# A two-layer macaron block on 8 cores: sigmoid and root of the gated recurrence leave VectorE, expert 0 is copied whole by ScalarE, and the order of the work is set anew

## The chip, the cores and the metric

One Trainium2 chip runs the same program on its 8 cores; each core takes 2 of the 16 sequences, and the cores don't exchange data. The metric is the device time of the slowest core in microseconds (us). Engines are named as in the profile: PE is TensorE (PEld its weight loads), DVE is VectorE, ACT is ScalarE, POOL is GpSimd, SP is SyncE, which issues the DMAs.

## The reference, cut to what matters

Six stages follow one another: feed-forward, a mixer with attention, feed-forward, a mixture of experts (MoE), a gated recurrence (called GLA in the kernel), the MoE again. What the change touches is the GLA, the MoE and the places where the other stages lie beside them.

```python
# gated recurrence (GLA): 16 heads of size 8
def step(S, inp):
    q_t, k_t, v_t, gk_t = inp
    S = jnp.exp(gk_t)[..., None] * S + k_t[..., None] * v_t[..., None, :]
    return (S, jnp.einsum('bhdv,bhd->bhv', S, q_t) * SCALE)
...
o = o * jax.lax.rsqrt(jnp.mean(o * o, axis=-1, keepdims=True) + EPS) * g_norm_w
g = x @ Wg
o = o * (g * jax.nn.sigmoid(g))
o = o @ Wo
# mixture of experts (MoE): 8 heads of size 64, 8 experts, one chosen for each token and head
gates = jax.nn.sigmoid((x @ w_gate)...)
gm = one_hot(argmax(gates)) * gates
values = jnp.einsum('bhne,ehdk,bnd->bhnk', gm, value_experts, x)
attn = softmax(where(causal_mask, min, q k^T * SCALE))
out = jnp.einsum('bhij,bhjk->bhik', attn, values)
out = jnp.einsum('bhne,ehkd,bhnk->bhnd', gm, output_experts, out).sum(heads)
# the block; LN is the layer norm, T = 256 tokens, 128 channels
x = x + 0.5 * ffn0(LN(x)); x = x + mixer(LN(x)); x = x + 0.5 * ffn0(LN(x))
x = x + 0.5 * moe(LN(x));  x = x + gla(LN(x));   x = x + 0.5 * moe(LN(x))
```

## The kernel before

A core works on its two sequences A and B (n = 0, 1), each two tiles of 128 tokens. After the first feed-forward and mixer, the rest is four **runs** of the MoE: run 0 for A and run 1 for B in the first MoE, runs 2 and 3 for A and B in the second. Beside each run another stage is laid: beside run 0 the end of B's mixer with its feed-forward, beside run 1 the GLA of A, beside run 2 the GLA of B, beside run 3 nothing.

Each engine's instructions stand in an order written out by hand. A stage is a generator that yields a slot number before each of its steps; a run calls `beside.until(slot)` (the stage beside it) and `following.until(slot)` (the front of the next run: layer norm, logits, q and k projection) as it goes, and the tables `GLA_AT`, `END_AT`, `FFN_AT` and `FRONT_AT` hold the slots of each step on each engine (in run 0 less a base of 100). An engine executes strictly in that order and stops at each semaphore wait. The slots of a run are: 1 to 8 head h of the scores, 9 to 16 the transposes of the probabilities, 17 after the weighing, 18 to 33 the 16 output steps.

What a run does, with the names used below:

- **Value step j** (16 of them, `expert_values`, L1117 to L1119): PE computes for one tile and one expert the values of all heads, into one of two banks. j = 0, 1 are the two tiles for expert 0.
- **Select j** (L1281): DVE copies from that bank into `mixer_vaug` the heads whose token chose the expert (copy_predicated under `onehot`). A value step waits for the select two before it.
- **Scores and softmax**: PE L1100/L1102, DVE L1293 (row maximum), ACT L1214 (exp), PE L1143 (transpose), ACT L1223.
- **Weigh** (L1156): PE, probabilities by values; it needs all selects. Its result o is multiplied by coefficients on DVE (L1318, two halves, tile `mixer_probs`), **o half 0 and 1** below.
- **Pick g** (L1326, DVE, 16 per run, tiles `all_turned_place` and `moe_picked`, three buffers): o under the masks of two experts; **output step g** (L1170, PE): times the output weights, into one bank. Pick g waits for output step g-3, and o half 1 stands ahead of pick 2.
- At the end DVE adds the bank to x (L1331), and the next layer norm can start.

The GLA beside a run: layer norm, projections, the four chunks of outer product (L465) and scan (L476) on DVE, the products with q on POOL (L485, two halves), the sum over rows on PE (L495, two halves), transposes (L1407), squares on ACT (L1454), their mean on DVE (`gla_ms`, L1505/L1507), the root, the normed o on DVE (L1510, tile `mixer_on`), the product with the gate on POOL (L1484), transposes (L1412) and projection (L1417) on PE, and DVE adds to x (L1514). The root is Ln and Exp on ACT (`root_guess`, L207/L208) with one Newton step on DVE (`refine_root`, L213 to L215). The gate's sigmoid is Exp on ACT (L1448), 1 added on POOL (L1473), and a reciprocal on DVE (L1502, 128x256).

The mixer's end (run 0): transposes L869, normalisation on DVE L901/L904, transposes L879, projection L886, DVE adds to x (L910); then the feed-forward: layer norm (L164 to L183, with its root on POOL, L174, a pow of two columns), transposes L198, matmul L354, DVE adds to x (L389). The front of the next run: layer norm on DVE and POOL, transposes L198, copies on ACT (L1021/L1022), the low part on POOL (L1041), logits (L994) and projections (L973 to L975) on PE.

Of the kernel before, what the change touches and what calls it, by code (L numbers as in the profile page):

```python
# [19 lines left out]
ALU = mybir.AluOpType  # L20
# [42 lines left out]
GLA_AT = {"tensor": (3, 5, 6, 7, 8, 9, 11, 12, 14, 17, 18, 22, 23), "scalar": (3, 3, 5, 6, 6, 7, 12, 20, 20, 27, 30),  # L63
          "pool": (2, 8, 13, 13, 14, 14, 14), "vector": (0, 1, 6, 8, 10, 12, 13, 16, 20, 22, 24)}
# [392 lines left out]
def outer_and_scan(dve, s, v_bank, v_bias, n, chunk):  # L457
# [745 lines left out]
def moe_scalar(act, k, s, r, beside, following):  # L1203
# [67 lines left out]
def moe_vector(dve, chain, k, s, r, beside, following):  # L1271
# [3 lines left out]
    def select(j):  # L1275
# [3 lines left out]
        if j >= TILES:  # L1279
            dve.wait_ge(s.selected, of(r, j - TILES + 1, SEL))  # L1280
# [58 lines left out]
def gla_stage(nc, k):  # L1339
# [425 lines left out]
```

## Time and profile before

| what | value |
|---|---|
| time, median of 3 runs | 297.28 us (296.82 to 298.05) |
| the profiled execution: its time | 296.38 us |
| its span on the slowest core (core 1) | 294.6 us |
| spans of the other cores | 290.0 to 294.5 us |
| busy on core 1: PE, DVE, ACT, POOL | 89%, 72%, 42%, 19% |

The profiled execution took 1.8 us more than the span of its slowest core, and the median of the three runs lies 0.9 us above the profiled execution. Times in the rows are from the start of a core's span. A row of the timeline gives start, duration, engine, line, operation, the tile written and the tiles read, the shapes, how many instructions of that group, and, in brackets, how long the engine had been idle before it and what ended that. The trace counts two passes for one fp32 matmul, so an output step of 4 matmuls is a row of x8.

### The profile page before, as it was taken

How to read it: one execution, taken by the hardware profiler on the slowest of the kernel's cores; microseconds unless marked ns; L12 is line 12 of the kernel's file. 1: busy time of each engine (PE TensorE's matmuls, PEld its weight loads, DVE VectorE, ACT ScalarE, POOL GpSimd, SP SyncE). 2: the span in 40 equal slices, each digit the busy share in tenths (PEclk: the TensorE clock that was granted, in tenths of full speed). 3: DMA queues.
4: the chain of work that ended last, by engine and by line, in shares of the span. 5: the costliest groups of instructions: out<-in, count | busy, mean ns of one | idle time of the engine just before them, and what ended most of it. 6: DMA issues, size and time to landing. Idle time of an engine off the chain costs nothing.

```text
span 294.6 us, 5158 instructions; the slowest of 8 cores (290.0 to 294.6 us)
## 1 busy us (share of the span) xinstructions
PE 262.6 (89%) x1933; PEld 198.7 (67%) x1933; DVE 213.0 (72%) x532; ACT 124.7 (42%) x356; POOL 56.9 (19%) x57
## 2 busy tenths in 40 slices
PE   8878799998799998789999788799987969999896
PEld 6556576447655566789767457796764759867696
DVE  2648978938396547575869987579698966797683
ACT  2154365832578971013378411215971104377000
POOL 5222005991100000120000441200035121000000
PEclk9999999999999999699999999999998999999999
DMA  7994000000009320000191200005702000066200
GB/s 170 321 334 174 0 2 0 3 0 2 0 4 200 88 75 0 2 0 2 22 238 33 72 2 2 0 0 129 164 5 72 0 0 2 23 163 140 57 2 18
DMA packets 7433, 18.57 MB, mean 63 GB/s; under 512 B 944, under 2 KB 4464, under 8 KB 7152
## 3 DMA queue, kind: packets, MB, share of 16 engines
q1 hardware_dynamic: 7408, 18.24, 23.7%
q8 instruction: 15, 0.25, 0.4%
q14 instruction: 10, 0.08, 0.1%
HBM read 17.81 MB, written 0.43 MB: 62 GB/s over the span
## 4 chain that ended last, share of the span: by engine, by line
PE 51%; DVE 27%; issue 7%; POOL 6%; ACT 5%; DMA 3%; POOLq 0%; SPq 0%; DVEq 0%; ACTq 0%
PE bank L1170 14%; DVE all_states L476 5%; PE bank L191 4%; PE bank L1117 4%; PE bank L809 3%; DVE mixer_vaug L1281 3%; PE bank L1119 3%; PE bank L1118 3%; DVE all_turned_place L1326 2%; PE bank L793 2%; DVE all_norm L183 2%; POOL all_rstd L174 2%; PE bank L1102 2%; PE bank L1100 2%; POOL all_prod L485 2%
## 5 line engine op out<-in xcount | busy, mean ns | idle before, releaser
L1281 DVE COPY_PREDICATED mixer_vaug<-moe_onehot,bank 128x512 f32<-128x512 uint32 x64 | 45.1, 728 | 15.9 <-PE bank L1119 15.7
L1170 PE MATMUL bank<-all_pack_moe_o,all_turned_place 128*128 128x128 f32 x352 | 46.8, 283 | 4.3 <-DVE all_turned_place L1326 4.0
L1170 PEld LDWEIGHTS bank<-all_pack_moe_o,all_turned_place 128*128 128x128 f32 x352 | 43.4, 197 | 6.3 <-issue 3.5
L191 PE MATMUL bank<-all_clock_rows 128*128 128x256 bf16 x275 | 38.5, 288 | 1.1 <-POOL all_clock_rows L239 1.1
L1326 DVE TENSOR_TENSOR all_turned_place<-moe_masks,mixer_probs 128x512 f32<-128x512 bf16 x44 | 30.7, 716 | 12.1 <-PE bank L1170 11.9
L1117 PE MATMUL bank<-all_experts_high,moe_n_high 128*128 128x512 f32 x64 | 30.7, 480 | 4.2 <-DVE mixer_vaug L1281 4.1
L191 PEld LDWEIGHTS bank<-all_clock_rows 128*128 128x128 bf16 x275 | 26.8, 103 | 9.6 <-issue 2.9
L1214 ACT ACTIVATE mixer_probs<-mixer_probs,moe_minus_max 128x128 f32<-128x128 f32 x64 | 28.3, 444 | 5.9 <-DVE moe_minus_max L1293 5.8
L476 DVE TENSOR_TENSOR_SCAN all_states<-all_decay,all_states 128x256 f32<-128x256 f32 x32 | 27.5, 899 | 0.0
L1223 ACT ACTIVATE all_turned_place<-bank,moe_top_gate 128x256 f32<-128x256 f32 x64 | 23.2, 418 | 10.0 <-PE bank L1143 9.8
L174 POOL TENSOR_TENSOR all_rstd<-all_var_eps,all_minus_half 128x2 f32<-128x2 f32 x12 | 8.8, 731 | 90.9 <-DVE all_var_eps L169 90.7
L1119 PE MATMUL bank<-all_experts_high,moe_n_low 128*128 128x512 f32 x64 | 25.5, 398 | 0.0
L1118 PE MATMUL bank<-all_low_moe_v,moe_n_high 128*128 128x512 f32 x64 | 25.2, 394 | 0.0
L1170 PE MATMUL bank<-all_pack_moe_o,moe_picked 128*128 128x128 f32 x160 | 22.5, 286 | 1.7 <-DVE moe_picked L1326 1.4
L1170 PEld LDWEIGHTS bank<-all_pack_moe_o,moe_picked 128*128 128x128 f32 x160 | 20.3, 199 | 2.6 <-DVE moe_picked L1326 2.6
L1117 PEld LDWEIGHTS bank<-all_experts_high,moe_n_high 128*128 128x128 f32 x64 | 12.0, 188 | 13.2 <-DVE mixer_vaug L1281 9.9
L485 POOL TENSOR_TENSOR all_prod<-all_states,all_qT 128x1024 f32<-128x1024 f32 x6 | 14.2, 2373 | 30.3 <-DVE all_states L476 30.3
L1293 DVE CUSTOM_DVE_ANT_0 mixer_probs<-bank,all_pack_moe_masks 128x128 f32<-128x128 f32 x64 | 19.0, 355 | 1.0 <-PE bank L1102 0.6
L1326 DVE TENSOR_TENSOR moe_picked<-moe_masks,mixer_probs 128x512 f32<-128x512 bf16 x20 | 15.0, 751 | 2.3 <-PE bank L1170 1.6
L1143 PE MATMUL bank<-all_pack_ffn,mixer_probs 128*128 128x128 f32 x96 | 16.2, 278 | 0.2
L1143 PEld LDWEIGHTS bank<-all_pack_ffn,mixer_probs 128*128 128x128 f32 x96 | 11.4, 140 | 5.7 <-ACT all_turned_place L1223 2.7
L1119 PEld LDWEIGHTS bank<-all_experts_high,moe_n_low 128*128 128x128 f32 x64 | 12.1, 189 | 2.8
(212 smaller groups left out, 440.4 us busy)
## 6 DMA issues: line engine op xcount, KB each, us to landing
moe_masks<-masks_out SPq DMA_DIRECT2D x32, 256.0 KB, 6.2
all_pack_moe_v<-in_moe_v SPq DMA_DIRECT2D x1, 2048.0 KB, 16.7
all_pack_moe_o<-in_moe_o SPq DMA_DIRECT2D x1, 2048.0 KB, 22.4
moe_coefs<-coefs_out SPq DMA_DIRECT2D x8, 256.0 KB, 4.1
all_pack_mix_back<-in_mix_back SPq DMA_DIRECT2D x1, 640.0 KB, 8.9
all_pack_moe_front<-in_moe_front SPq DMA_DIRECT2D x1, 608.0 KB, 11.2
all_pack_mix_front<-in_mix_front SPq DMA_DIRECT2D x1, 581.5 KB, 7.0
all_pack_gla<-in_gla SPq DMA_DIRECT2D x1, 520.5 KB, 22.9
```

The lines of the kernel that those rows point to most:

```text
L191: pe.matmul(k.bank[bank][:, T:2 * T], k.clock_rows[:, 0:P], k.clock_rows[:], start=fresh, stop=True, skip_group_check=True)
L476: dve.tensor_tensor_scan(s.M[:, e, :], s.decay[:, n, :], s.kv[:, e, :], 0.0, ALU.mult, ALU.add).then_inc(s.scan_done, 1)
L485: eng.tensor_tensor(s.prod[:, e, :], s.M[:, e, :], s.qT[:, n, :].unsqueeze(1).broadcast_to([P, D // 2, T]), ALU.mult).then_inc(s.prod_read ...
L1117: pe.matmul(out, high, k.experts_high[:, e, :], start=True, stop=False)
L1118: pe.matmul(out, high, k.experts_low[:, e, :], start=False, stop=False)
L1119: pe.matmul(out, low, k.experts_high[:, e, :], start=False, stop=True).then_inc(s.experts_ready, 1)
L1143: ins = pe.transpose(s_banks[h % 2][:, b * P:(b + 1) * P], s.probs[:, h, b * P:(b + 1) * P], w["ident"])
L1170: ins = pe.matmul(acc[:, t * C:(t + 1) * C], s.picked[g % 3][:, j, t * P:(t + 1) * P], w["moe_o"][:, p, e + j, :], start=(g == 0 and j == ...
L1214: ins = act.activation(s.probs[:, h, at], s.probs[:, h, at], ACT.Exp, scale=-1.0, bias=s.minus_max[:, h, t:t + 1], accum_out=s.sums[:, t * ...
L1223: ins = act.activation(s.probsT[:, h, at], s_banks[h % 2][:, at], ACT.Copy, scale=s.top_gate[:, t * EH + h:t * EH + h + 1])
L1281: dve.copy_predicated(s.values[:, t, :, :], s.onehot[:, t, :, e:e + 1].bitcast(U32).broadcast_to([P, EH, EK]), e_banks[j % 2][:, :].rearra ...
L1326: dve.tensor_tensor(s.picked[g % 3], s.masks[:, p, e:e + 2, :], s.oT[:, p, :].unsqueeze(1).broadcast_to([P, 2, T]), ALU.mult).then_inc(s.p ...
```

## The change

Four things change, and the tables with them.

1. GLA, sigmoid: ACT computes Exp, then Ln(1 + .), then Exp of the negative, in four instructions with the copy of the gate (slot 17). POOL's addition of 1 and DVE's reciprocal are gone.
2. GLA, root: POOL raises `ms` to the power -1/2 in one instruction of 32 columns (`minus_half` is widened from 2 to 32 columns). ACT's Ln and Exp and DVE's Newton step are gone.
3. GLA, outer product: one DVE instruction of 128x512 for each chunk where there were two of 128x256; the first scan of a chunk now waits for the whole.
4. MoE, runs 1 to 3: ACT copies the banks of value steps 0 and 1 whole into `values`, ahead of the softmax; selects 0 and 1 are gone, and selects 2 and 3 wait for the copies. Run 0 keeps them.

```diff
-GLA_AT = {"tensor": (3, 5, 6, 7, 8, 9, 11, 12, 14, 17, 18, 22, 23), "scalar": (3, 3, 5, 6, 6, 7, 12, 20, 20, 27, 30),
-          "pool": (2, 8, 13, 13, 14, 14, 14), "vector": (0, 1, 6, 8, 10, 12, 13, 16, 20, 22, 24)}
+GLA_AT = {"tensor": (3, 5, 6, 7, 8, 9, 11, 12, 14, 16, 17, 22, 23), "scalar": (3, 3, 5, 6, 6, 7, 17, 17, 20, 27),
+          "pool": (2, 8, 13, 13, 17, 17, 20, 21), "vector": (0, 1, 6, 8, 10, 12, 13, 20, 21, 25)}
...
-END_AT = {"tensor": (115, 116, 117), "scalar": (116,), "vector": (115, 118)}
-FFN_AT = {"tensor": (120, 121), "scalar": (120,), "pool": (118, 119), "vector": (118, 119, 124)}
-FRONT_AT = {"tensor": (25, 26, 26, 27), "scalar": (31, 32, 32, 32), "pool": (20, 20), "vector": (25, 25, 30, 32, 33)}
+END_AT = {"tensor": (114, 115, 116), "scalar": (115,), "vector": (114, 116)}
+FFN_AT = {"tensor": (119, 120), "scalar": (119,), "pool": (116, 118), "vector": (116, 118, 123)}
+FRONT_AT = {"tensor": (26, 27, 27, 28), "scalar": (31, 32, 32, 32), "pool": (25, 25), "vector": (25, 26, 31, 32, 33)}
...
-    for e in (2 * chunk, 2 * chunk + 1):
-        v = v_bank[:, (e % 2) * T:(e % 2 + 1) * T]
-        if v_bias is None:
-            ins = dve.tensor_tensor(s.kv[:, e, :], v, s.kT[:, n, :], ALU.mult)
-        else:
-            ins = dve.scalar_tensor_tensor(s.kv[:, e, :], v, v_bias[:, e:e + 1], s.kT[:, n, :], ALU.add, ALU.mult)
-        ins.then_inc(s.kv_done, 1)
+    if v_bias is None:
+        dve.tensor_tensor(s.kv[:, 2 * chunk:2 * chunk + 2, :], v_bank[:, :].rearrange("p (e t) -> p e t", t=T),
+                          s.kT[:, n, :].unsqueeze(1).broadcast_to([P, 2, T]), ALU.mult).then_inc(s.kv_done, 2)
+    else:
...
+    if r:
+        for j in range(TILES):
+            act.wait_ge(s.experts_ready, of(r, j + 1, SEL))
+            act.activation(s.values[:, j, :, :].rearrange("p h e -> p (h e)"), k.bank[E_BANKS[j % 2]][:, :],
+                           ACT.Copy).then_inc(s.selected, 1)
...
-        if j >= TILES:
+        if r and j < 2 * TILES:
+            dve.wait_ge(s.selected, of(r, TILES, SEL))
+        elif j >= TILES:
...
-            select(h)
+            if r == 0 or h >= TILES:
+                select(h)
...
-    act.activation(s.gate[:], x[:, 0:TILES * C], ACT.Copy)
-    act.activation(s.gate_exp[:], x[:, 0:TILES * C], ACT.Exp, scale=-1.0).then_inc(s.gate_exp_ready, 1)
+    chain.link(act.activation(s.gate_exp[:], x[:, 0:TILES * C], ACT.Exp, scale=-1.0))
+    act.activation(s.gate[:], x[:, 0:TILES * C], ACT.Copy).then_inc(s.gate_exp_ready, 1)
+    chain.link(act.activation(s.gate_exp[:], s.gate_exp[:], ACT.Ln, bias=1.0))
+    act.activation(s.gate_exp[:], s.gate_exp[:], ACT.Exp, scale=-1.0).then_inc(s.sigmoid_ready, 1)
...
-    root_guess(act, chain, s, s.ms, n)
-    yield at[10]
...
-    pool.tensor_scalar(s.gate_exp[:], s.gate_exp[:], 1.0, None, ALU.add).then_inc(s.one_added, 1)
-
...
+    pool.wait_ge(s.z_ready, n + 1)
+    pool.tensor_tensor(s.rs[:], s.ms[:], k.minus_half[:], ALU.pow).then_inc(s.root_ready, 1)
+    yield at[7]
...
-    dve.wait_ge(s.one_added, n + 1)
-    dve.reciprocal(s.gate_exp[:], s.gate_exp[:]).then_inc(s.sigmoid_ready, 1)
-    yield at[8]
...
-    yield at[9]
-    refine_root(dve, chain, s, s.ms, n)
+    yield at[8]
+    dve.wait_ge(s.root_ready, n + 1)
...
-        k.minus_half = k.sb("minus_half", [P, TILES])
+        k.minus_half = k.sb("minus_half", [P, TILES * H])
```

What the tables do to the order is seen in three places.

First, VectorE in run 0, from the last selects to pick 2. `mixer_probs` is a half of o, `all_turned_place` and `moe_picked` are picks, L901/L904 the mixer's normalisation, L910 its addition to x, L164 to L183 the feed-forward's layer norm. Before:

```order
L1281 COPY_PREDICATED mixer_vaug<-moe_onehot,bank 128x512 x5
L901 RECIPROCAL mixer_rden<-bank 128x16 x2
L904 TENSOR_TENSOR mixer_on<-bank,mixer_rden 128x128 x2
L1281 COPY_PREDICATED mixer_vaug<-moe_onehot,bank 128x512
L1318 TENSOR_TENSOR mixer_probs<-bank,moe_coefs 128x512
L1326 TENSOR_TENSOR all_turned_place<-moe_masks,mixer_probs 128x512
L910 TENSOR_TENSOR all_x<-all_x,bank 128x256
L164 BN_STATS all_stats<-all_x 128x6 x2
...
L1326 TENSOR_TENSOR all_turned_place<-moe_masks,mixer_probs 128x512
L183 TENSOR_SCALAR all_norm<-all_x,all_mean_var,all_rstd 128x128 x2
L1318 TENSOR_TENSOR mixer_probs<-bank,moe_coefs 128x512
L1326 TENSOR_TENSOR moe_picked<-moe_masks,mixer_probs 128x512
```

With the change:

```order
L1288 COPY_PREDICATED mixer_vaug<-moe_onehot,bank 128x512 x4
L901 RECIPROCAL mixer_rden<-bank 128x16 x2
L904 TENSOR_TENSOR mixer_on<-bank,mixer_rden 128x128 x2
L1288 COPY_PREDICATED mixer_vaug<-moe_onehot,bank 128x512 x2
L910 TENSOR_TENSOR all_x<-all_x,bank 128x256
L164 BN_STATS all_stats<-all_x 128x6 x2
...
L1326 TENSOR_TENSOR mixer_probs<-bank,moe_coefs 128x512
L1334 TENSOR_TENSOR all_turned_place<-moe_masks,mixer_probs 128x512
L183 TENSOR_SCALAR all_norm<-all_x,all_mean_var,all_rstd 128x128 x2
L1334 TENSOR_TENSOR all_turned_place<-moe_masks,mixer_probs 128x512
L1326 TENSOR_TENSOR mixer_probs<-bank,moe_coefs 128x512
L1334 TENSOR_TENSOR moe_picked<-moe_masks,mixer_probs 128x512
```

The mixer's end stands one select earlier, and the addition to x with the statistics stands ahead of o half 0 instead of between picks 0 and 1. On PE the steps L869, L879 and L886 each move up by one value step, so that L886 now stands ahead of the weighing.

Second, TensorE in run 1 (run 2 is the same), from the last value step. L1156 is the weighing (its eight rows are cut to the first and last), L495 the sum over rows, second half, L1407 the transposes for the squares. Before:

```order
L1119 MATMUL bank<-all_experts_high,moe_n_low 128x512
L1156 MATMUL bank<-all_turned_place,mixer_vaug 64x256 x2
...
L1156 MATMUL bank<-all_turned_place,mixer_vaug 64x128 x2
L495 MATMUL bank<-all_prod,all_pack_mix_back 32x256 x4
L1170 MATMUL bank<-all_pack_moe_o,all_turned_place 128x128 x4
L1407 MATMUL bank<-all_pack_ffn,mixer_qk_sq 128x128 x2
L1170 MATMUL bank<-all_pack_moe_o,all_turned_place 128x128 x4
```

With the change:

```order
L1124 MATMUL bank<-all_experts_high,moe_n_low 128x512
L495 MATMUL bank<-all_prod,all_pack_mix_back 32x256 x4
L1161 MATMUL bank<-all_turned_place,mixer_vaug 64x256 x2
...
L1161 MATMUL bank<-all_turned_place,mixer_vaug 64x128 x2
L1414 MATMUL bank<-all_pack_ffn,mixer_qk_sq 128x128 x2
L1175 MATMUL bank<-all_pack_moe_o,all_turned_place 128x128 x8
```

The sum over rows, which waits for POOL's second product, now stands ahead of the weighing, and the transposes ahead of output step 0. Further down, the front of the next run stands one output step later (its transposes after output step 8 instead of 7).

Third, VectorE in run 1, from the mean of the squares (`gla_ms`) to the normed o (`mixer_on`). Before:

```order
L1505 TENSOR_REDUCE gla_ms<-mixer_qk_sq 128x32
L1507 TENSOR_SCALAR gla_ms<-gla_ms 128x32
L1326 TENSOR_TENSOR all_turned_place<-moe_masks,mixer_probs 128x512 x2
L213 TENSOR_TENSOR gla_rs<-gla_guess,gla_ms 128x32
L214 SCALAR_TENSOR_TENSOR gla_rs<-gla_rs,gla_guess 128x32
L215 SCALAR_TENSOR_TENSOR gla_rs<-gla_rs,gla_guess 128x32
L1510 TENSOR_TENSOR mixer_on<-bank,gla_rs 128x256
```

With the change:

```order
L1509 TENSOR_REDUCE gla_ms<-mixer_qk_sq 128x32
L1511 TENSOR_SCALAR gla_ms<-gla_ms 128x32
L1334 TENSOR_TENSOR all_turned_place<-moe_masks,mixer_probs 128x512
L1514 TENSOR_TENSOR mixer_on<-bank,gla_rs 128x256
L1334 TENSOR_TENSOR all_turned_place<-moe_masks,mixer_probs 128x512
```

The Newton step is gone, and the normed o stands after pick 3 instead of after pick 4; DVE waits there for POOL's root.

## Rows read from the trace of the kernel before

**Rows 1.** Page, part 4: shares of the chain that ended last.

```profile
PE 51%; DVE 27%; issue 7%; POOL 6%; ACT 5%; DMA 3%; POOLq 0%; SPq 0%; DVEq 0%; ACTq 0%
```

**Rows 2.** Chain of work, in order of time: start, duration, what.

```profile
192.35 5.36 PE bank L1170 x48
```

**Rows 3.** Timeline, core 1, PE, tail of run 0.

```profile
112.35 2.88 PE L1156 MATMUL bank<-all_turned_place,mixer_vaug 128*64 128x256 f32 x32
...
117.98 1.16 PE L1170 MATMUL bank<-all_pack_moe_o,all_turned_place 128*128 128x128 f32 x8 [1.22 <-DVE all_turned_place L1326]
120.52 2.07 PE L1170 MATMUL bank<-all_pack_moe_o,moe_picked 128*128 128x128 f32 x8 [1.38 <-DVE moe_picked L1326]
...
130.16 0.42 PE L198 MATMUL bank<-all_pack_ffn,all_norm 128*128 128x128 f32 x2 [0.50 <-DVE all_norm L183]
```

**Rows 4.** Timeline, core 1, PE, tail of run 1.

```profile
168.80 0.50 PE L1117 MATMUL bank<-all_experts_high,moe_n_high 128*128 128x512 f32 x1 [1.14 <-DVE mixer_vaug L1281]
...
174.69 1.13 PE L1170 MATMUL bank<-all_pack_moe_o,all_turned_place 128*128 128x128 f32 x8 [1.15 <-DVE all_turned_place L1326]
...
180.74 0.44 PE L1412 MATMUL bank<-all_pack_ffn,mixer_oT 128*128 128x128 f32 x2 [0.74 <-POOL mixer_oT L1484]
...
186.05 0.41 PE L198 MATMUL bank<-all_pack_ffn,all_norm 128*128 128x128 f32 x2 [1.26 <-DVE all_norm L183]
```

**Rows 5.** Groups by line and shape, ACT.

```profile
L1016 ACT ACTIVATE moe_kT<-bank 128x512 f32<-128x512 f32 x8 | 4.8, 598 | 4.0 <-PE bank L975 3.5
```

**Rows 6.** Timeline, core 1, ACT, head of run 1.

```profile
146.80 0.40 ACT L1214 ACTIVATE mixer_probs<-mixer_probs,moe_minus_max 128x128 f32<-128x128 f32 x1 [0.99 <-DVE moe_minus_max L1293]
```

**Rows 7.** Timeline, core 1, DVE, tail of run 1.

```profile
171.43 1.75 DVE L1502 RECIPROCAL mixer_qk<-mixer_qk 128x256 f32<-128x256 f32 x1 [0.90 <-POOL mixer_qk L1473]
173.10 0.63 DVE L1318 TENSOR_TENSOR mixer_probs<-bank,moe_coefs 128x512 f32<-128x512 f32 x1
...
177.12 0.18 DVE L1507 TENSOR_SCALAR gla_ms<-gla_ms 128x32 f32<-128x32 f32 x1
...
179.08 0.42 DVE L1510 TENSOR_TENSOR mixer_on<-bank,gla_rs 128x256 f32<-128x256 f32 x1
...
187.75 1.09 DVE L1326 TENSOR_TENSOR moe_picked<-moe_masks,mixer_probs 128x512 f32<-128x512 bf16 x1
```

**Rows 8.** Timeline, core 1, DVE, tail of run 0.

```profile
114.04 0.69 DVE L1318 TENSOR_TENSOR mixer_probs<-bank,moe_coefs 128x512 f32<-128x512 f32 x1 [1.26 <-PE bank L1156]
...
115.90 0.42 DVE L910 TENSOR_TENSOR all_x<-all_x,bank 128x256 f32<-128x256 f32 x1 [0.44 <-PE bank L886]
...
119.03 0.68 DVE L1318 TENSOR_TENSOR mixer_probs<-bank,moe_coefs 128x512 f32<-128x512 f32 x1
```

**Rows 9.** Core 1 in one stretch: length, PE busy, granted clock, DMA.

```profile
120.00:121.00 1.00, 0.48 (x2) 0.50 0.00 0
```

**Rows 10.** Timeline, core 7, PE, tail of run 0.

```profile
120.15 1.16 PE L1170 MATMUL bank<-all_pack_moe_o,moe_picked 128*128 128x128 f32 x8 [1.38 <-DVE moe_picked L1326]
...
126.94 0.41 PE L198 MATMUL bank<-all_pack_ffn,all_norm 128*128 128x128 f32 x2 [0.50 <-DVE all_norm L183]
```

**Rows 11.** Timeline, core 1, POOL, run 1.

```profile
168.20 2.37 POOL L485 TENSOR_TENSOR all_prod<-all_states,all_qT 128x1024 f32<-128x1024 f32 x1 [3.64 <-DVE all_states L476]
...
187.23 1.06 POOL L1041 TENSOR_TENSOR moe_n_low<-all_nT,moe_n_high 128x256 fp32r<-128x256 f32 x1 [1.97 <-ACT all_nT L1022]
```

**Rows 12.** Groups by line and shape, POOL: count, busy us, mean ns.

```profile
L485 POOL TENSOR_TENSOR all_prod<-all_states,all_qT 128x1024 f32<-128x1024 f32 x6 | 14.2, 2373 | 30.3 <-DVE all_states L476 30.3
...
L174 POOL TENSOR_TENSOR all_rstd<-all_var_eps,all_minus_half 128x2 f32<-128x2 f32 x12 | 8.8, 731 | 90.9 <-DVE all_var_eps L169 90.7
...
L1475 POOL TENSOR_TENSOR mixer_qk<-mixer_qk,all_pack_gla 128x256 f32<-128x256 f32 x2 | 1.3, 640 | 0.0
```

**Rows 13.** Cores of the profiled execution: span, mean granted clock.

```profile
core 1: 294.6 us, clock 0.983
...
core 7: 290.5 us, clock 1.000
```

More of the change, by code:

```diff
@@ L461, in outer_and_scan @@
     dve.wait_ge(s.v_ready, of(n, chunk + 1, D // 2))
-    for e in (2 * chunk, 2 * chunk + 1):
-        v = v_bank[:, (e % 2) * T:(e % 2 + 1) * T]
-        if v_bias is None:
-            ins = dve.tensor_tensor(s.kv[:, e, :], v, s.kT[:, n, :], ALU.mult)
-        else:
-            ins = dve.scalar_tensor_tensor(s.kv[:, e, :], v, v_bias[:, e:e + 1], s.kT[:, n, :], ALU.add, ALU.mult)
-        ins.then_inc(s.kv_done, 1)
+    if v_bias is None:
+        dve.tensor_tensor(s.kv[:, 2 * chunk:2 * chunk + 2, :], v_bank[:, :].rearrange("p (e t) -> p e t", t=T),
+                          s.kT[:, n, :].unsqueeze(1).broadcast_to([P, 2, T]), ALU.mult).then_inc(s.kv_done, 2)
+    else:
+        for e in (2 * chunk, 2 * chunk + 1):
+            dve.scalar_tensor_tensor(s.kv[:, e, :], v_bank[:, (e % 2) * T:(e % 2 + 1) * T], v_bias[:, e:e + 1],
+                                     s.kT[:, n, :], ALU.add, ALU.mult).then_inc(s.kv_done, 1)
     if chunk == 0:
@@ L1351, in gla_stage @@
     s.ms = s.sb("ms", [P, TILES * H])
-    s.guess = s.sb("guess", [P, TILES * H])
     s.rs = s.sb("rs", [P, TILES * H])
     s.minus_bg = s.sb("minus_bg", [P, 1])
-    (s.low_psum, s.low_ready, s.gate_psum, s.gate_exp_ready, s.gate_ready, s.one_added, s.sigmoid_ready, s.o_sq_ready,
-     s.z_ready, s.guess_ready, s.on_ready, s.gated_ready, s.on_turned, s.onT_ready, s.out_ready, s.x_done, s.oT_ready,
+    (s.low_psum, s.low_ready, s.gate_psum, s.gate_exp_ready, s.gate_ready, s.sigmoid_ready, s.o_sq_ready,
+     s.z_ready, s.root_ready, s.on_ready, s.gated_ready, s.on_turned, s.onT_ready, s.out_ready, s.x_done, s.oT_ready,
      s.o_rows, s.bg_ready) = s.sems(
-        "low_psum", "low_ready", "gate_psum", "gate_exp_ready", "gate_ready", "one_added", "sigmoid_ready", "o_sq_ready",
-        "z_ready", "guess_ready", "on_ready", "gated_ready", "on_turned", "onT_ready", "out_ready", "x_done", "oT_ready",
+        "low_psum", "low_ready", "gate_psum", "gate_exp_ready", "gate_ready", "sigmoid_ready", "o_sq_ready",
+        "z_ready", "root_ready", "on_ready", "gated_ready", "on_turned", "onT_ready", "out_ready", "x_done", "oT_ready",
         "o_rows", "bg_ready")
@@ L1507, in gla_vector @@
     dve.tensor_scalar(s.ms[:], s.ms[:], 1.0 / D, RMS_EPS, ALU.mult, ALU.add).then_inc(s.z_ready, 1)
-    yield at[9]
-    refine_root(dve, chain, s, s.ms, n)
+    yield at[8]
+    dve.wait_ge(s.root_ready, n + 1)
     dve.tensor_tensor(s.on[:].rearrange("p t (e h) -> p t e h", h=H), u[:, 0:TILES * C].rearrange("p (t e h) -> p t e h", e=D, h=H),
                       s.rs[:].rearrange("p (t h) -> p t h", h=H).unsqueeze(2).broadcast_to([P, TILES, D, H]), ALU.mult).then_inc(s.on_ready, 1)
-    yield at[10]
+    yield at[9]
     dve.wait_ge(s.out_ready, n + 1)
```

## The prediction

> **What bounds the kernel now.** I read the chain of work that ended last first: half of it is PE and a quarter DVE [rows 1], so the path is neither engine alone but the places where one waits for the other. Then I went through the timeline of each run, PE first, and looked for PE's idle times. In the heads of runs 1 to 3 (scores and value steps) PE has hardly any gap, and from the projections to the end of a run it has none: six output steps take 5.36 us without a break, 0.89 us each [rows 2]. A change on DVE or ACT is worth nothing there. PE is idle in the tails. In run 0 it waits 1.22 and 1.38 us for picks 1 and 2 [rows 3]. In run 1 it waits 1.14 us for a select, 1.15 us for pick 0, 0.74 us for the gated o and 1.26 us for the layer norm of the next run [rows 4]; run 2 repeats this 56 us later, and run 3 has no GLA. So what the change is worth is read in the tails of runs 0, 1 and 2, up to PE's transposes L198 of the next front. Behind them the order is the same and full, with one output step less, since in the change nine of them instead of eight stand ahead of L198.
>
> **What takes nothing off the path.** Selects 0 and 1 go from DVE to ACT in three heads where PE is the full engine; only value step 3 waited for select 1, about 0.1 us. ACT's two copies are priced by a 128x512 copy from a bank, 0.598 us [rows 5]: 1.2 us ahead of the softmax. ACT waited 0.99 us for DVE before the third exp of run 1 [rows 6] and again a little later, so it has caught up before PE wants the first probabilities. Without that cover they would cost 1.2 us a run. Merging two products of 128x256 gives nothing: a pair was issued in 0.65 us, one 128x512 of that kind takes 0.63 us [rows 7], and the scan behind it now waits for all of it. I put the copies and the merge together at 0, with 0.25 us a run to either side. The gate's four ACT instructions stand after the last transposed probabilities, where ACT has nothing else to do.
>
> **Run 0, only its order changes.** Before, DVE goes from o half 0 through pick 0 to the addition to x, which waits for L886 behind the weighing, then to the statistics, pick 1 and the norm behind POOL's root, and comes to o half 1 only at 119.03 [rows 8]. That is why picks 1 and 2 are late. In the change, worked forward with the same durations: L869 moves ahead of a value step and the weighing starts at 112.65 instead of 112.35 [rows 3], waits for the last select until 113.05 and ends at 115.5. L886 is done at 112.6, so the addition to x starts at 113.0 and the variance is there at 114.35, while PE weighs. O half 0 follows at 114.5, pick 0 at 115.2, the norm at 115.85 (POOL has long finished), picks 1 and 2 at 116.35 and 117.6. Output steps 0 to 2 start at 115.9, 117.0 and 118.3; the feed-forward's matmul ends at 119.65. From there picks 6 and 7 wait for their buffers, that is for PE (121.6), the statistics follow at 122.25, POOL takes 0.73, the norm ends at 124.55, and PE, which has not been idle, reaches L198 at 125.05. Before, L198 stood at 130.16 on core 1 [rows 3], with one output step fewer behind it: 130.16 - 125.05 + 0.89 = 6.0 us.
>
> Not all of this is the order. On core 1 the granted clock fell to half, 1.2 GHz, after the two idle times [rows 9], and from output step 2 to L198 it took 9.64 us where core 7, at 2.4 GHz throughout, took 6.79 [rows 3, 10]. So 2.85 us of core 1's gain is clock, and core 7 gains 6.0 - 2.85 = 3.15. The chances below rest on 3.15, for a core that stays at 2.4 GHz.
>
> **Runs 1 and 2.** Up to the last value step (168.80) [rows 4] nothing moves. POOL's second product ends at 170.57 [rows 11]. The sum over rows now stands ahead of the weighing and takes 0.6, so the weighing runs from 171.2 to 174.0 (a row of 2.88 us where nothing holds it, [rows 3]), 1.0 us later than before. Against that, the reciprocal of 1.75 us that held up o half 0 until 173.10 is gone [rows 7]. O half 0 started about 1.6 us after the start of a weighing [rows 3, 8], so it starts at 172.8, and output step 0 1.59 us behind it as before, at 174.4, where it stood at 174.69 [rows 4]; the transposes of 0.22 us that followed it are already done. Gain so far 0.5 us.
>
> Then DVE: picks 0 and 1, o half 1 at 174.7, pick 2, the mean of squares, ready at 176.85 instead of 177.30 [rows 7]. POOL's root takes P. DVE issues pick 3 until 177.4 and then stands at the normed o until 176.95 + P. Behind it wait pick 4 and with it output step 4, and the gated o. Before, the normed o came 1.78 us after the mean (two ACT instructions, two picks, the Newton step) [rows 7]. From the normed o on, durations are as before: 1.66 us to the transposes of the gated o [rows 4, 7], which no longer find PE idle, and the addition to x. The statistics come directly behind it where pick 7 used to stand between. With P = 0.72 the norm is ready at 184.2 and L198, after output step 8, at 184.3 instead of 186.05 [rows 4]: 1.75 + 0.89 = 2.64 us. Each us of P above that comes off it, since DVE does nothing else meanwhile.
>
> **The price P.** The trace has a pow of two columns, 0.731 us, and plain tensor_tensor of 256 columns at 0.640 and of 1024 at 2.373 [rows 12]: 2.26 ns a column, so two plain columns would cost below 0.1, and 0.66 us of the pow's price is the power itself. If that is paid once for each instruction, 32 columns cost 0.731 + 30 x 2.26 ns = 0.80 us. If it is paid for each column, they cost 0.07 + 16 x 0.66 = 10.6 us. No row lies between. I take the row of the same operation on the same engine, and add half of its excess again for 30 more columns: 1.1 us. Then a run gains 2.64 - 0.38 = 2.26, less up to 0.25 for the merge: 2.2 us. At P = 3.4 a run gains nothing; at P = 4.9 runs 1 and 2 lose what run 0 gains.
>
> One rule speaks against the move. Pick 3 runs while POOL computes the root, and the same pairing is seen before: a pick beside POOL's subtraction took 1.09 us, not 0.69, and the subtraction 1.06 [rows 7, 11]. If the pair costs each 0.4 us again, pick 3 ends at 177.8, still before the root at 178.05, and only what POOL loses counts, at most 0.4 us a run, 0.8 in all. The Trainium skill (GPSIMD Engine Reference, Key points) says that GpSimd shares its SBUF interfaces with VectorE and contends with DVE instructions that have two SBUF inputs, as picks have; the trace agrees by these rows. By the rule the total below would be 288.8 rather than 288; by the range it changes nothing.
>
> **The sum.** For a core at 2.4 GHz: 290.5 on core 7 [rows 13] - 3.15 - 2 x 2.2 = 283.0. The slowest core is not such a one: core 1 stands 4.1 us above core 7 [rows 13], most of it for half the clock after idle times. Run 0's idle times go, those of runs 1 and 2 stay (before the weighing there will be a new one of 1.0 us), so I leave the slowest core 3 us above the others: 286. The profiled execution took 1.8 us more than its span, hence 287.8, and the median of the runs lay 0.9 above the profiled one: 288.7. I say **288**, 3% less than 297.28; core 1 by itself (294.6 - 6.0 - 4.4 = 284.2, with the 2.7 us outside the span 286.9) and 288.7 stand on either side.
>
> **Rivals.**
> - **The root is paid by the column** (slower). The excess in 32 columns, P = 10.6: DVE stands still 10 us before pick 4, a run loses 10.6 - 3.4 = 7.2. For it: 0.66 us is much for two columns if it were only setting up. Against it: nothing in the trace has more columns. 288.7 + 4.4 + 14.4 = 307; slower than before from P of about 5 on. Chance 0.14.
> - **The root costs 2.5 to 5 us.** It eats all of runs 1 and 2 and leaves run 0: 291 to 296. Chance 0.13.
> - **The clock falls in runs 1 and 2.** Before the weighing PE will be idle for 0.5, 1.1 and 1.0 us in little over 4 us, more than the 1.2 and 1.4 after which it fell in run 0 [rows 3, 9]. Run 0's price of 2.85 us once or twice on the slowest core, where my sum has 3: up to 3 more, 290.5 to 294. Against it: core 7 had such gaps in both runs and kept 2.4 GHz [rows 13]. Chance 0.15.
> - **The new order of run 0 does not pay**, as the weighing waits for the ACT copy behind L879 or the select behind L904 by more than I count: 3.15 lost, 291.5 to 297. Chance 0.1.
>
> **How the numbers follow.** The forecast with its own range, 284 to 290.5, has 0.48. From 284 to 297 all but the first rival's far end and a small part below lie inside. I take 0.5% (1.5 us) as the least that the measurement tells from no change: faster is below 295.8, which takes the forecast, the clock, most of the middle price and half of the last rival: 0.79; within 0.5% 0.07; slower 0.14.
>
> **What would show it.** In run 0: the addition to x ahead of o half 0, no idle time of PE at output steps 1 and 2, and L198 near 125 on every core. In run 1: POOL's root of 32 columns near 1 us (the most telling row), no reciprocal, the weighing 1 us later than now behind the sum over rows, output step 0 0.4 us earlier from the last value step on, the normed o less than 1.5 us behind the mean. In heads: value steps at the same distance, ACT's copies hidden, and run 3 as long as before, as its tail waits for a transfer. The prediction is wrong if the root takes over 3 us, or if PE's clock falls in more places than it does now.

## The result, and the profile after

The changed kernel takes **303.22 us** (median of 4 runs, 302.64 to 304.11) where the kernel before took 297.05 on the same chip: a ratio of 1.0208, 95% interval 1.0168 to 1.0248. It is slower, by about 2%; the prediction was 288 us, 284 to 297. Every ratio, here and below, is taken from fast executions alone, against the kernel before on the same chip; the few slow ones, most of them with the cores of one die at a lower clock, stand in no ratio. The spans, with the mean granted clock, are now alike on all cores (299.7 to 301.5 us), and all have half-clock stretches:

```profile
core 2: 301.5 us, clock 0.960
...
core 7: 299.7 us, clock 0.965
```

Core 7, which ran at clock 1.000 before [rows 13], lost 9.2 us; core 1 lost 6.1.

**Run 0 went as predicted.** The timeline of PE on core 1 (columns as in [rows 3]; the weighing is L1156 and an output step L1170 in the changed kernel too, which the order of PE with the change names L1161 and L1175):

```profile
112.78 2.83 PE L1156 MATMUL bank<-all_turned_place,mixer_vaug 128*64 128x256 f32 x32
116.00 2.18 PE L1170 MATMUL bank<-all_pack_moe_o,all_turned_place 128*128 128x128 f32 x16 [0.38 <-DVE all_turned_place L1334]
...
125.30 0.41 PE L198 MATMUL bank<-all_pack_ffn,all_norm 128*128 128x128 f32 x2
```

No idle time is left at output steps 1 and 2, and L198 stands at 125.30 instead of 130.16 [rows 3], with one output step less behind it.

**Run 1 of core 1, up to the mean of squares, too.** The same view, from the last value step:

```profile
163.11 0.50 PE L1117 MATMUL bank<-all_experts_high,moe_n_high 128*128 128x512 f32 x1 [1.21 <-DVE mixer_vaug L1288]
...
165.51 2.82 PE L1156 MATMUL bank<-all_turned_place,mixer_vaug 128*64 128x256 f32 x32
168.26 0.44 PE L1414 MATMUL bank<-all_pack_ffn,mixer_qk_sq 128*128 128x128 f32 x2
168.71 2.02 PE L1170 MATMUL bank<-all_pack_moe_o,all_turned_place 128*128 128x128 f32 x16
...
178.22 2.08 PE L1170 MATMUL bank<-all_pack_moe_o,all_turned_place 128*128 128x128 f32 x8 [5.20 <-DVE all_turned_place L1334]
...
186.68 0.41 PE L198 MATMUL bank<-all_pack_ffn,all_norm 128*128 128x128 f32 x2
```

The weighing begins 2.40 us after that value step, and output step 0 after 5.60. Then output step 4 (178.22) finds PE idle for 5.20 us, and takes twice as long as usual: 2.08 instead of 1.13 us [rows 4]. What it waits for is seen on DVE and POOL of core 1:

```profile
171.03 0.18 DVE L1511 TENSOR_SCALAR gla_ms<-gla_ms 128x32 f32<-128x32 f32 x1
171.12 0.69 DVE L1334 TENSOR_TENSOR all_turned_place<-moe_masks,mixer_probs 128x512 f32<-128x512 bf16 x1
177.14 0.42 DVE L1514 TENSOR_TENSOR mixer_on<-bank,gla_rs 128x256 f32<-128x256 f32 x1 [5.33 <-POOL gla_rs L1488]
```

```profile
171.29 5.82 POOL L1488 TENSOR_TENSOR gla_rs<-gla_ms,all_minus_half 128x32 f32<-128x32 f32 x1 [4.94 <-DVE gla_ms L1511]
177.64 1.10 POOL L1492 TENSOR_TENSOR mixer_oT<-mixer_on,mixer_qk 128x256 f32<-128x256 f32 x1 [0.54 <-DVE mixer_on L1514]
184.83 1.07 POOL L174 TENSOR_TENSOR all_rstd<-all_var_eps,all_minus_half 128x2 f32<-128x2 f32 x1 [6.09 <-DVE all_var_eps L169]
...
198.99 0.69 POOL L174 TENSOR_TENSOR all_rstd<-all_var_eps,all_minus_half 128x2 f32<-128x2 f32 x1 [10.07 <-DVE all_var_eps L169]
```

The root of 32 columns takes **5.82 us**, on every core and in both runs. DVE stands before the normed o until 177.14, 5.93 us behind the mean where it was 1.78, and picks 4 and 5 stand behind it. PE's clock falls in the wait. Core 1 by stretches (length, busy time of PE, PEld, DVE, ACT, POOL with counts, granted clock, DMA):

```profile
172.00:178.00 6.00, 1.02 (x8) 0.82 (x8) 0.86 (x2) 0.00 (x0) 5.46 (x2) 0.96 0.00 0
178.00:184.00 6.00, 5.78 (x27) 5.79 (x28) 3.23 (x7) 0.38 (x1) 0.74 (x1) 0.50 0.01 3
```

The clock also falls ahead of the weighing, on six cores in run 1 (2 to 7) and on six in run 2 (all but 2 and 3). From L198 to the mean of squares these take 0.7 to 2.0 us longer than the cores whose clock holds there. Core 1 does so in run 2, where the weighing starts at 227.82:

```profile
225.00:233.00 8.00, 7.38 (x46) 4.20 (x47) 3.31 (x6) 1.26 (x4) 3.08 (x3) 0.57 0.00 0
```

From L198 to L198, runs 1 and 2 take 61.95 and 62.28 us on core 7, where they took 55.85 and 56.33.

### The profile page after: what moved, and what is told of

It is laid out like the page before. It is cut to its first block, busy times and chain, and to the rows that moved or that the text cites. A ratio compares the mean times of both kernels' runs of the same rounds, so it can differ in the third digit from the quotient of the medians.

```text
span 301.5 us, 5148 instructions; the slowest of 8 cores (299.7 to 301.5 us)
## 1 busy us (share of the span) xinstructions
PE 267.0 (89%) x1933; PEld 203.3 (67%) x1933; DVE 205.1 (68%) x510; ACT 128.2 (43%) x362; POOL 68.1 (23%) x57
## 4 chain that ended last, share of the span: by engine, by line
PE 56%; DVE 20%; issue 10%; POOL 8%; ACT 5%; POOLq 0%; DVEq 0%; ACTq 0%
PE bank L1170 17%; PE bank L191 5%; DVE all_states L476 4%; PE bank L1117 4%; POOL gla_rs L1488 4%; PE bank L809 3%; PE bank L1119 3%; PE bank L1118 3%; DVE mixer_vaug L1288 3%; PE bank L793 2%; PE bank L1143 2%; PE bank L1102 2%; PE bank L1100 2%; DVE all_states L463 2%; POOL all_prod L485 2%
## 5 line engine op out<-in xcount | busy, mean ns | idle before, releaser
L1170 PE MATMUL bank<-all_pack_moe_o,all_turned_place 128*128 128x128 f32 x352 | 47.6, 287 | 11.8 <-DVE all_turned_place L1334 11.2
L1170 PEld LDWEIGHTS bank<-all_pack_moe_o,all_turned_place 128*128 128x128 f32 x352 | 44.0, 200 | 14.2 <-DVE all_turned_place L1334 12.5
L1288 DVE COPY_PREDICATED mixer_vaug<-moe_onehot,bank 128x512 f32<-128x512 uint32 x58 | 40.9, 727 | 16.7 <-PE bank L1119 16.5
L174 POOL TENSOR_TENSOR all_rstd<-all_var_eps,all_minus_half 128x2 f32<-128x2 f32 x12 | 9.5, 795 | 90.0 <-DVE all_var_eps L169 89.9
L1170 PE MATMUL bank<-all_pack_moe_o,moe_picked 128*128 128x128 f32 x160 | 23.4, 293 | 0.3 <-DVE moe_picked L1334 0.2
L1170 PEld LDWEIGHTS bank<-all_pack_moe_o,moe_picked 128*128 128x128 f32 x160 | 21.2, 206 | 0.8 <-DVE moe_picked L1334 0.8
L1488 POOL TENSOR_TENSOR gla_rs<-gla_ms,all_minus_half 128x32 f32<-128x32 f32 x2 | 11.6, 5818 | 11.4 <-DVE gla_ms L1511 11.4
```

The source lines that it names most:

```text
L1170: ins = pe.matmul(acc[:, t * C:(t + 1) * C], s.picked[g % 3][:, j, t * P:(t + 1) * P], w["moe_o"][:, p, e + j, :], start=(g == 0 and j == ...
L1288: dve.copy_predicated(s.values[:, t, :, :], s.onehot[:, t, :, e:e + 1].bitcast(U32).broadcast_to([P, EH, EK]), e_banks[j % 2][:, :].rearra ...
L1488: pool.tensor_tensor(s.rs[:], s.ms[:], k.minus_half[:], ALU.pow).then_inc(s.root_ready, 1)
```

## The experiments

**The root alone undone.** POOL's instruction is gone; ACT's Ln and Exp and DVE's Newton step stand directly ahead of the normed o:

```diff
+    root_guess(act, chain, s, s.ms, n)
...
-    pool.tensor_tensor(s.rs[:], s.ms[:], k.minus_half[:], ALU.pow).then_inc(s.root_ready, 1)
...
-    dve.wait_ge(s.root_ready, n + 1)
+    refine_root(dve, chain, s, s.ms, n)
```

> The changed kernel with one part undone: the root is again Ln and Exp on ACT and the Newton step on DVE, directly ahead of the normed o; all else stays. Theory A (POOL's root of 32 columns, 5.82 us, and the half clock behind the wait for it are the whole loss): mean of squares to normed o about 1.4 us instead of 6.1, PE not idle for 5.2 us before output step 4, no half clock from there to L198; L198 to L198 of runs 0 to 1 about 54 us instead of 62, both runs together 16 us less, so 303.2 - 16 = about 287, between 285 and 290. Rival B (the new order of runs 1 and 2 loses by itself, with the sum over rows ahead of the weighing and the clock that falls there): L198 to L198 stays at 56 us or more, and the time at 292 or more.

Measured: 289.81 us (287.37 to 290.99), ratio to before 0.9754 (0.9697 to 0.9810). Spans, and the timeline of DVE on core 1:

```profile
core 1: 284.7 us, clock 1.000
core 2: 288.3 us, clock 0.976
```

```profile
170.95 0.18 DVE L1511 TENSOR_SCALAR gla_ms<-gla_ms 128x32 f32<-128x32 f32 x1
171.05 0.68 DVE L1334 TENSOR_TENSOR all_turned_place<-moe_masks,mixer_probs 128x512 f32<-128x512 bf16 x1
171.69 0.19 DVE L213 TENSOR_TENSOR gla_rs<-gla_guess,gla_ms 128x32 f32<-128x32 f32 x1
...
172.37 0.42 DVE L1514 TENSOR_TENSOR mixer_on<-bank,gla_rs 128x256 f32<-128x256 f32 x1
```

The normed o now comes 1.24 us behind the mean, as it would with a root of 1.13 us on POOL, which is nearly the value that the prediction took. L198 to L198 is 54.36 and 54.53 us on core 1. Theory A stands: all else in the change together is worth 7 us, and the root turned that into a loss.

**The root's price by columns.**

```diff
-    pool.tensor_tensor(s.rs[:], s.ms[:], k.minus_half[:], ALU.pow).then_inc(s.root_ready, 1)
+    w = (16, 8)[n]
+    pool.tensor_tensor(s.rs[:, 0:w], s.ms[:, 0:w], k.minus_half[:, 0:w], ALU.pow).then_inc(s.root_ready, 1)
```

> The changed kernel with the root of 16 columns in run 1 and of 8 columns in run 2 (the other columns of the root are left at 1, so the output is not the reference's). Theory A (a fixed part of 0.36 us and 0.171 us a column, the line through 0.70 us for 2 and 5.82 us for 32): 3.1 us in run 1 and 1.7 us in run 2; PE idle before output step 4 for 2.5 and 1.1 us; L198 to L198 57 to 59 us in run 1 and 55 in run 2; the time 288 to 292. Rival B (the price is not in the columns but a step, for instance from one operand size on): the two durations are alike, near 0.8 or near 5.8 us.

Measured: 294.64 us, ratio 0.9925 (0.9900 to 0.9950), so above the expected 288 to 292. POOL on core 5:

```profile
171.08 3.29 POOL L1490 TENSOR_TENSOR gla_rs<-gla_ms,all_minus_half 128x16 f32<-128x16 f32 x1 [4.92 <-DVE gla_ms L1513]
...
229.20 2.03 POOL L1490 TENSOR_TENSOR gla_rs<-gla_ms,all_minus_half 128x8 f32<-128x8 f32 x1 [6.42 <-DVE gla_ms L1513]
```

2.03, 3.29 and 5.82 us for 8, 16 and 32 columns lie on one line: 0.76 us and 0.158 us a column. No step, so rival B falls. The two are longer than the expected 1.7 and 3.1, as I had drawn the line from a root of 2 columns that has no pick beside it. Part of the reason why the time is higher than expected shows in run 1 of two cores, each with the same wait of 2.67 us before output step 4; core 0, then core 5:

```profile
176.18 1.58 PE L1171 MATMUL bank<-all_pack_moe_o,all_turned_place 128*128 128x128 f32 x8 [2.67 <-DVE all_turned_place L1335]
...
183.92 0.41 PE L198 MATMUL bank<-all_pack_ffn,all_norm 128*128 128x128 f32 x2
```

```profile
175.48 1.16 PE L1171 MATMUL bank<-all_pack_moe_o,all_turned_place 128*128 128x128 f32 x8 [2.67 <-DVE all_turned_place L1335]
...
181.61 0.41 PE L198 MATMUL bank<-all_pack_ffn,all_norm 128*128 128x128 f32 x2
```

Behind the same wait the clock fell on core 0 and not on core 5: 7.74 us to L198 against 6.13. It fell on four of the eight cores (0, 2, 3 and 6), with a price of 1.2 to 2.3 us. Most of the rest is the clock ahead of the weighing, which fell on five cores in run 1 and on all eight in run 2: L198 to L198 of run 2 is 56.2 to 57.3 us, where I expected 55. On the slowest core (6) those two falls cost 1.6 us each and the one behind the wait 1.2.

**PE kept busy in the wait.**

```diff
     for g in range(SPREADS):
+        if r in (1, 2) and g == 4:
+            keep_clock(pe, k, 0, 46, fresh=True)
         expert_outputs(g)
```

> The changed kernel with 46 matmuls of zero rows on PE ahead of output step 4 of runs 1 and 2 (about 5.0 us at 2.4 GHz, into a part of a bank that nothing reads). They compute nothing for the output. Theory A (3.3 us of each run's loss is the half clock that follows PE's 5.2 us of idleness): granted clock 1.0 from output step 4 to L198 on every core, L198 about 3.3 us earlier in each run, the time 6 to 7 us less than 303.2, 296 to 297.5. Rival B (the clock falls anyway, or what follows is bound by DVE and POOL and not by PE): not under 301.

Measured: 300.16 us, ratio 1.0117 (1.0084 to 1.0150), 3.1 less than with the idle wait: between the two theories. PE on core 1, and one stretch (columns as above):

```profile
173.40 5.19 PE L191 MATMUL bank<-all_clock_rows 128*128 128x256 bf16 x46
178.76 1.16 PE L1170 MATMUL bank<-all_pack_moe_o,all_turned_place 128*128 128x128 f32 x8 [0.18 <-DVE all_turned_place L1336]
...
183.61 1.16 PE L1170 MATMUL bank<-all_pack_moe_o,moe_picked 128*128 128x128 f32 x8 [0.33 <-DVE moe_picked L1336]
184.90 0.41 PE L198 MATMUL bank<-all_pack_ffn,all_norm 128*128 128x128 f32 x2
```

```profile
178.00:184.00 6.00, 5.49 (x47) 5.00 (x45) 4.96 (x12) 0.39 (x1) 2.06 (x2) 1.00 0.00 0
```

The clock stays at 2.4 GHz, and the normed o is followed by L198 after 7.22 us on all cores; in the changed kernel that took 8.55 to 9.54. So the half clock behind the wait costs 1.3 to 2.3 us a run, less than the 3.3 that I had taken. Part of the half clock lies in the wait itself (a granted clock of 0.79 from 177 to 178 on core 1 of the changed kernel), and at full clock PE waits 0.33 us for a pick before L198. The slowest cores (298.8 us) kept a second fall ahead of the weighing, which these matmuls don't reach.

Core 1's run 1, where the clock held up to the mean, closes with this: 54.36 without the new root, 4.70 for the longer way to the normed o (5.93 - 1.24), 2.3 for the clock: 61.4; measured 61.38.

**Run 0's order alone**, on the kernel before (the lines of `END_AT` and `FFN_AT` in the diff above, nothing else).

> The kernel before with only the two tables of run 0 changed (the mixer's end one value step earlier, its addition to x and the statistics ahead of o half 0; the feed-forward one slot earlier). Theory A (run 0's gain is this order): PE not idle before output steps 1 and 2 of run 0, no half clock there, L198 of the first front near 125.0 less at most 0.9 on all cores; undisturbed cores 2 to 3 us shorter, the slowest 4 to 6, the time 291 to 294. Rival B (the gain needs the later front of the next run, which is not changed here): L198 where it was, the time 296 to 298.

Measured: 293.01 us (290.90 to 295.62), ratio 0.9848 (0.9796 to 0.9901). PE on core 0:

```profile
111.93 2.83 PE L1156 MATMUL bank<-all_turned_place,mixer_vaug 128*64 128x256 f32 x32
115.14 2.18 PE L1170 MATMUL bank<-all_pack_moe_o,all_turned_place 128*128 128x128 f32 x16 [0.38 <-DVE all_turned_place L1326]
...
124.06 0.41 PE L198 MATMUL bank<-all_pack_ffn,all_norm 128*128 128x128 f32 x2 [0.50 <-DVE all_norm L183]
```

12.1 us from the weighing to L198, where core 7 took 15.0 before at 2.4 GHz: 2.8 us are the order. The clock holds through run 0 on all cores. Theory A stands.

**The other parts, each undone on the kernel with the root back** (L198 to L198 of undisturbed cores there, those whose clock holds in runs 1 and 2: 54.35 and 54.52). First selects 0 and 1, on DVE again:

```diff
-    if r:
-        for j in range(TILES):
-            act.wait_ge(s.experts_ready, of(r, j + 1, SEL))
-            act.activation(s.values[:, j, :, :].rearrange("p h e -> p (h e)"), k.bank[E_BANKS[j % 2]][:, :],
-                           ACT.Copy).then_inc(s.selected, 1)
...
-        if r and j < 2 * TILES:
-            dve.wait_ge(s.selected, of(r, TILES, SEL))
-        elif j >= TILES:
+        if j >= TILES:
...
-            if r == 0 or h >= TILES:
-                select(h)
+            select(h)
```

> The kernel with the root back (its undisturbed cores: 284.7 us, L198 to L198 54.4 and 54.5 us), and selects 0 and 1 of runs 1 to 3 back on DVE instead of ACT's copies. Theory A (heads are bound by PE, and at their end by DVE's scans, which the early selects don't reach): L198 to L198 within 0.25 us of 54.4 and 54.5, run 3 as long as before, undisturbed cores within 0.5 us of 284.7. Rival B (the freed 1.4 us of DVE in each head count): value steps 14 and 15 wait longer for selects, 0.5 to 1.4 us more a run, undisturbed cores 286 to 289.

291.29 us, ratio 0.9867 (0.9805 to 0.9930), L198 to L198 54.57 and 54.72: ACT's copies are worth 0.2 us a run. A. (The time is 1.5 us above that with the root back; the intervals of the two ratios overlap, and the slowest cores lose it to the clock or behind the last L198.)

The outer product in two instructions:

```diff
-        dve.tensor_tensor(s.kv[:, 2 * chunk:2 * chunk + 2, :], v_bank[:, :].rearrange("p (e t) -> p e t", t=T),
-                          s.kT[:, n, :].unsqueeze(1).broadcast_to([P, 2, T]), ALU.mult).then_inc(s.kv_done, 2)
+        for e in (2 * chunk, 2 * chunk + 1):
+            dve.tensor_tensor(s.kv[:, e, :], v_bank[:, (e % 2) * T:(e % 2 + 1) * T], s.kT[:, n, :],
+                              ALU.mult).then_inc(s.kv_done, 1)
```

> The kernel with the root back, and the GLA's outer product in two instructions of 128x256 a chunk instead of one of 128x512. Theory A (the merge is worth nothing: a pair of products takes as long as one, and the scan starts as early): L198 to L198 within 0.25 us of 54.4 and 54.5. Rival B (the merge saves a fixed part four times a run, where DVE is the last to finish in the head): 0.3 to 0.6 us more a run.

288.89 us, ratio 0.9754 (0.9715 to 0.9792), L198 to L198 54.09 and 54.19: the merge costs 0.3 us a run, neither A nor B. DVE, merged (core 1, root back) and apart (core 2):

```profile
150.74 0.67 DVE L463 TENSOR_TENSOR all_states<-bank,all_kT 128x512 f32<-128x512 f32 x1
151.51 1.28 DVE L476 TENSOR_TENSOR_SCAN all_states<-all_decay,all_states 128x256 f32<-128x256 f32 x2
```

```profile
150.50 0.74 DVE L464 TENSOR_TENSOR all_states<-bank,all_kT 128x256 f32<-128x256 f32 x2
151.16 1.26 DVE L477 TENSOR_TENSOR_SCAN all_states<-all_decay,all_states 128x256 f32<-128x256 f32 x2
```

The pair is longer by 0.07 us, but its scan starts 0.66 us after it began, not 0.77 (0.71 to 0.77 in the four chunks of this run): some 0.05 to 0.1 us a chunk.

The sigmoid as before, with Exp and the copy alone on ACT:

```diff
-    chain.link(act.activation(s.gate_exp[:], s.gate_exp[:], ACT.Ln, bias=1.0))
-    act.activation(s.gate_exp[:], s.gate_exp[:], ACT.Exp, scale=-1.0).then_inc(s.sigmoid_ready, 1)
...
+    pool.tensor_scalar(s.gate_exp[:], s.gate_exp[:], 1.0, None, ALU.add).then_inc(s.one_added, 1)
...
+    dve.reciprocal(s.gate_exp[:], s.gate_exp[:]).then_inc(s.sigmoid_ready, 1)
```

> The kernel with the root back, and the sigmoid as before: POOL adds 1 and DVE takes the reciprocal (1.7 us) ahead of o half 0; the order of PE stays as changed. Theory A (with the sum over rows ahead of the weighing DVE waits 2.3 us there anyway, and the reciprocal fits into that): it starts at about 0.9 us after POOL's second product, ends within 0.5 us of the time at which o half 0 could start, and costs 0 to 0.5 us a run. Rival B (as in the kernel before, it holds up o half 0): 1 us or more a run, undisturbed cores 287 or more.

291.11 us, ratio 0.9826 (0.9789 to 0.9863), L198 to L198 54.64 and 55.15. DVE on core 3:

```profile
166.40 1.75 DVE L1508 RECIPROCAL mixer_qk<-mixer_qk 128x256 f32<-128x256 f32 x1 [0.90 <-POOL mixer_qk L1481]
168.07 0.63 DVE L1326 TENSOR_TENSOR mixer_probs<-bank,moe_coefs 128x512 f32<-128x512 f32 x1
```

It ends 0.3 us after o half 0 could start. Moving the sigmoid is worth 0.3 to 0.6 us a run: A, a little over its upper end in run 2. The order of PE in runs 1 and 2 and the later front were not undone by themselves.

**The clock ahead of the weighing.** With the root back, five cores still fell to half clock there in run 1 and two in run 2. Zero matmuls in the three waits:

```diff
+        if r in (1, 2) and h >= 6:
+            pe.wait_ge(s.coefsT_ready, r + 1)
+            keep_clock(pe, k, 2, (4, 10)[h - 6], fresh=True)
         expert_values(EH + h)
...
+    keep_clock(pe, k, 2, 7, fresh=True)
     sum_states(pe, k, s, v[:, 0:T], n, 1)
```

> The kernel with the root back, and zero matmuls on PE in the three waits ahead of the weighing of runs 1 and 2 (4 ahead of value step 14, 10 ahead of step 15, 7 ahead of the sum over rows; they compute nothing for the output). Theory A (the difference between the slowest core, 288.3 us, and undisturbed ones, 284.5, is the half clock behind these waits): granted clock 1.0 through the weighing of both runs on all cores, all spans at 284.5 to 286, the time 286 to 288 against 289.8 without them. Rival B (the clock falls anyway, as it does on some cores at other places): the slowest core at 287 or more and the time within 1 us of 289.8; if the zero matmuls end late, undisturbed cores are longer by what they overrun.

Core 2 in the weighing, with the root back, and with the zero matmuls too:

```profile
166.00:170.00 4.00, 4.00 (x36) 2.36 (x30) 0.64 (x1) 0.38 (x1) 0.92 (x2) 0.64 0.00 0
```

```profile
166.00:170.00 4.00, 3.99 (x41) 3.25 (x38) 3.23 (x6) 0.38 (x1) 0.00 (x0) 1.00 0.00 0
```

All cores hold 2.4 GHz there, L198 to L198 is 54.34 to 54.42 on all eight in run 1 and 54.49 to 54.57 in run 2, and the time is not better: 290.67 us, ratio 0.9811 (0.9776 to 0.9846). So theory A has the clock right and the time wrong, and the slowest core and the time are as in rival B. The slowest cores (287.9 us) now lose in run 3. The last combination shows where.

**Two products and the zero matmuls together.**

> The kernel with the root back, the outer product in two instructions, and the zero matmuls in the three waits ahead of the weighing of runs 1 and 2 (they compute nothing for the output). If the two effects add: L198 to L198 54.1 us in both runs on all cores; spans 283.8 where run 3 does not wait for its coefficients; the time 288 to 290, as the slowest core is then one that waits for them. If the zero matmuls were worth their place: under 287.5.

289.26 us (288.18 to 289.54), ratio **0.9735** (0.9701 to 0.9770), the lowest of all, and not clearly under the two products alone. L198 to L198 is 54.1 to 54.3 on all cores. DVE in run 3 of core 2, whose span is 287.5:

```profile
267.05 0.69 DVE L1330 TENSOR_TENSOR mixer_probs<-bank,moe_coefs 128x512 f32<-128x512 f32 x1 [3.01 <-DMA moe_coefs<-coefs_out]
```

O half 0 waits 3.01 us for its coefficients; on core 6 (283.7) it was 1.84, and without a late transfer it is 1.26, for PE. Why the transfer is late on some cores was not tried.

**The root with nothing beside it.** The normed o stands ahead of pick 3 (`GLA_AT`, slot 20 instead of 21).

> The changed kernel with the normed o ahead of pick 3, so that DVE stands still while POOL takes the root of 32 columns. Theory A (a pick that runs beside it costs POOL's instruction 0.37 us, once, whatever its length, as it seems to do with the root of 2 columns, 0.70 and 1.07 us): the root takes 5.45 us. Rival B (no cost, and the root of 2 columns is longer for another reason): 5.82 us as before. In both cases pick 3 comes later and PE waits ahead of output step 3 instead of step 4; the time within 2 us of 303.

```profile
171.71 5.44 POOL L1488 TENSOR_TENSOR gla_rs<-gla_ms,all_minus_half 128x32 f32<-128x32 f32 x1 [5.83 <-DVE gla_ms L1511]
```

5.44 us on all cores; the time, of one execution, is 305.35 us, a little above the expected 301 to 305. The pick costs the root 0.38 us, at 32 columns as at two (0.69 and 1.07). A.

## Why the prediction was wrong

- **The price P failed.** "I take the row of the same operation on the same engine, and add half of its excess again for 30 more columns: 1.1 us." It is 5.82. By the runs a root costs 0.39 us once and 0.158 a column, and 0.37 more with a pick beside it. So about half of the two-column row's excess of 0.66 us does go by the column (0.31), but 30 more columns cost that 15 times over, 4.7 us, and not once again, 0.33. The value lies between my two bounds, which were a factor of 13 apart, and I went to the lower one because the row lay there; but that row has two columns, and can't tell a fixed part from one by the column. By the prediction's own formula, P = 5.82 gives 288 + 2 x 4.7 = 297.4, no change.
- **A wait was priced as a wait only.** "Each us of P above that comes off it." Behind 5.2 us of idleness PE also runs at half clock, 1.3 to 2.3 us a run, and in one or both of runs 1 and 2 of every core a fall ahead of the weighing took up to 2.0 more (there it was a rival). On core 7 the two make 5.7 us, about what is missing from 297.4 to 303.2. The first rival's 307 left this out as well. Why the clock falls ahead of the weighing on some cores and not on others stays open.
- **The rival "paid by the column"** had the kind and the sign; its size was too high (10.6), and the middle rival's too low (5).
- **Run 0 was right:** 5.75 us on core 1 for 6.0 (130.16 - 125.30 + 0.89), 2.9 on core 7 for 3.15, in the order predicted.
- **Runs 1 and 2 up to the mean were right where the clock held:** on core 1 in run 1, weighing 2.40 us after the last value step (2.4 predicted), output step 0 after 5.60 (5.6), mean after 8.10 (8.05). It held so far on two cores in each run.
- **From the normed o to L198** I had 6.6 us; it is 7.22 at full clock. 0.35 of the difference is POOL's root of two columns: 1.07 us, as a pick now runs beside it, which I had weighed only for pick 3. And the transposes of the gated o, which I put 1.66 us behind the normed o as before, come after 2.07 (core 1, root back): output step 4, which waits for pick 4, stands ahead of them.
- **The pairing.** Beside the root pick 3 takes 0.69 us, as alone, and POOL's instruction loses 0.38: the half of the estimate that counted, 0.8 us in all. The Trainium skill (GPSIMD Engine Reference, Key points) has GpSimd contend with DVE instructions that have two SBUF inputs; the trace agrees for POOL, and here not for DVE.
- **Copies and merge at 0, within 0.25:** copies +0.2, merge -0.3 a run, together -0.1. With the root back the kernel takes 289.81, close to the 288 forecast for P = 1.1; a run then gains 1.5 and 1.8 us (54.36 and 54.53 against 55.85 and 56.33) where I had 2.2.

## What to carry to other kernels

Where one price has bounds that lie on both sides of the break-even, the sign of the change hangs on it, and the nearest row is no ground for choosing an end, least of all one that is too small to separate a fixed part from one by size. A wait that leaves PE idle for several us costs more than its length, since what follows may run at half clock. And a freed engine is worth what the next wait leaves: 1.4 us of selects taken from DVE gave 0.2.

## What the runs showed of the hardware

- POOL's power of 128 rows takes 0.39 us and 0.158 us a column: 5.44 us for 32 columns, where ACT's Ln and Exp (0.23 us each) and three DVE instructions (0.19 us each) did the same within 1.24 us, a pick included.
- A pick beside it adds 0.37 us once, at 2 columns as at 32.
- Around the same idle time of 2.67 us PE's clock fell on four cores and not on the other four; with 5.20 us it fell on all eight, in both runs.
